# Causal attention in one kernel: another order of the items, the feed-forward work moved into the attention, another rule for the weighings

**Profiler page.** How to read it: one execution, slowest core, us unless ns; L and a number is a source line. 1 busy time by engine, 2 the same in 40 slices (tenths; PEclk the granted TensorE clock), 3 DMA queues, 4 the chain that set the end, 5 groups by cost and what they waited for, 6 DMA issues and landing times.

```text
span 1631.4 us, 35911 instructions
## 1 busy us (share of the span) xinstructions
PE 1515.6 (93%) x14514; PEld 529.4 (32%) x14514; DVE 1394.4 (85%) x1733; ACT 1220.8 (75%) x2448; POOL 102.2 (6%) x165
## 2 busy tenths in 40 slices
PE   5999888889898999999899999999999999999997
PEld 3556422223232232232233323233333323232333
DVE  6533578989999999999999999999899898989773
ACT  4440145758687887888798989989898888888775
POOL 0000020100000000000000000000000000001112
PEclk9999757989999999999999999999999999999999
DMA  4887200000000000000000000000100101010000
GB/s 131 186 187 189 95 11 7 10 6 7 6 7 1 7 7 1 7 7 1 6 1 7 2 7 2 6 7 2 32 3 5 32 7 32 2 32 2 28 27 28
DMA packets 49966, 46.64 MB, mean 29 GB/s; under 512 B 7558, under 2 KB 49416, under 8 KB 49800
## 3 DMA queue, kind: packets, MB, share of 16 engines
q1 hardware_dynamic: 48570, 43.21, 10.4%
q10 hardware_dynamic: 1234, 1.13, 0.2%
HBM read 27.28 MB, written 16.78 MB: 27 GB/s over the span
## 4 chain that ended last, share of the span: by engine, by line
PE 60%; DVE 21%; ACT 5%; issue 2%; POOL 0%; POOLq 0%; ACTq 0%
PE acc L944 26%; DVE maxes L1018 20%; PE s L927 15%; PE s L904 15%; ACT probs L983 5%; PE s L908 3%; PE s L917 2%; DVE mrows L1050 1%; DVE o_t L1056 0%; DVE negmax L1039 0%; DVE mparts L1045 0%; DVE mparts L1044 0%; POOL probs L1001 0%; DVE l_rec L1060 0%; DVE on L1069 0%
## 5 line engine op out<-in xcount | busy, mean ns | idle before, releaser
L983 ACT ACTIVATE probs<-s 128x512 f32<-128x512 f32 (+3 forms) x2304 | 1164.7, 559 | 268.0 <-PE s L927 230.4
L1018 DVE TENSOR_REDUCE maxes<-s 128x2 f32<-128x1024 f32 (+3 forms) x1152 | 1219.3, 1120 | 66.9 <-PE s L908 52.7
L944 PE MATMUL acc<-probs,v_sb 128*17 128x256 f32 (+2 forms) x8704 | 661.5, 384 | 0.8 <-DVE o_t L1056 0.5
L904 PE MATMUL s<-k_st,q_st 48*128 48x512 f16 (+3 forms) x2304 | 436.5, 374 | 41.9 <-DVE maxes L1018 35.3
L927 PE MATMUL s<-q_st,k_st 50*128 50x512 f16 (+3 forms) x2304 | 435.3, 371 | 43.1 <-ACT probs L983 39.3
L904 PEld LDWEIGHTS s<-k_st,q_st 48*128 48x128 f16 x2304 | 125.0, 93 | 437.0 <-issue 431.5
L944 PEld LDWEIGHTS acc<-probs,v_sb 128*17 128x17 f32 x8704 | 154.3, 96 | 261.9 <-issue 224.0
L927 PEld LDWEIGHTS s<-q_st,k_st 50*128 50x128 f16 x2304 | 111.9, 93 | 249.1 <-ACT probs L983 184.8
L1001 POOL TENSOR_SCALAR_AFFINE_SELECT probs<-probs 128x512 f32<-128x512 f32 x128 | 81.4, 636 | 823.0 <-ACT probs L983 823.0
L908 PE MATMUL s<-mask,ident_b 128*128 128x128 bf16 x512 | 77.1, 235 | 0.0
L754 PE MATMUL qk_ps<-xnT,wqkv 128*128 128x512 f32 x128 | 63.6, 651 | 6.3 <-DVE stage L691 6.3
(11 more groups left out here) (80 smaller groups left out, 329.7 us busy)
## 6 DMA issues: line engine op xcount, KB each, us to landing
x_sb<-in_x SPq DMA_DIRECT2D x16, 512.0 KB, 4.5
qk_parts<-stage SPq DMA_DIRECT2D x32, 256.0 KB, 3.4
k_st<-qk_parts SPq DMA_DIRECT2D x48, 128.0 KB, 5.2
q_st<-qk_parts SPq DMA_DIRECT2D x192, 32.0 KB
rest_scratch<-x_sb SPq DMA_DIRECT2D x8, 512.0 KB, 3.0
rest<-rest_scratch SPq DMA_DIRECT2D x8, 512.0 KB, 4.0
out<-rest SPq DMA_DIRECT2D x32, 128.0 KB, 1.7
q_st<-mrows SPq DMA_DIRECT2D x64, 4.0 KB
```

The source lines that it names most:

```text
L904: last = mm(s1[:, slot + par, 0:n], q_at(SK, par, m, r, t * P, P), k_at(SK, par, 2 * g + r, at, n), start=True, stop=kc is not None)
L944: last = mm(acc[32 * j:32 * j + VW, a:b], v_sb[:, kc * NT + i, g * J + j, :], probs[:, mu % PROBS, j, a:b], start=(pos == 0 and a == q0), ...
L983: nc.scalar.activation(probs[:, mu % PROBS, j, q0:CH], s2[:, e % SCORE_BANKS, q0:CH], ACT.Exp, scale=scale).then_inc(exp_done, 1)
L1018: v.tensor_reduce(out=dst, in_=s1[:, slot:slot + 2, 0:n], axis=AX.X, op=ALU.max).then_inc(s1_read, 1)
```

**Timings so far.**

| stretch, us | length | PE (TensorE) | DVE (VectorE) | ACT (ScalarE) |
|---|---|---|---|---|
| 0 to 180: first stage | 180 | 155.3 | 79.8 | 54.8 |
| 180 to 360 | 180 | 155.5 | 151.2 | 93.4 |
| 360 to 900 | 540 | 503.0 | 528.8 | 448.0 |
| 900 to 1500 | 600 | 584.8 | 551.8 | 532.2 |
| 1500 to 1632 | 132 | 116.9 | 82.8 | 92.5 |
| all | 1632 | 1515.6 | 1394.4 | 1220.8 |

**Reference program.**

```python
xn = layernorm(x)                                   # x: 1 x 4096 x 256, f32
# causal attention of 16 heads of 16
q, k, v = split(xn @ w_qkv)                         # each 4096 x 256
s = einsum('bhqd,bhkd->bhqk', q, k) / sqrt(16)
w = softmax(where(causal, s, -inf))
attn = einsum('bhqk,bhkd->bhqd', w, v) -> 4096 x 256 @ w_out
# feed-forward with one expert of 8, chosen from the means of xn and xn^2
base = xn @ base_W.T + base_b
h = relu(xn @ down_W[idx] + down_b[idx])            # 4096 x 64
y = (h @ up_W[idx] + up_b[idx]) @ conv_W[idx].T + conv_b[idx]
out = x + attn + base + y
```

**Change tried.** ORDER becomes: chunk 0 with all four head groups, then chunks 7, 6, ... 1 with all four. The loops that made base and feed-forward at the end of the first stage are gone; the same matmuls are 48 "fills" (a hidden piece of 256 rows, then two base pieces of 128 rows) that the plan places between maxima, scores and weighings. They use the three banks of the scores; ScalarE empties them, GpSimd adds x, and the sums go to `rest_scratch` over four buffers. xnT lives on in `late`, and the outputs `on` and `rest` take its place once it has been read. `probs` has 5 slots for 4. The plan foresees when banks come free, and weighs when ScalarE would otherwise wait for a slot, or when neither of the two feeds falls dry by it; a weighing that follows another is counted without the cost of a switch.

```diff
-ORDER = [(qc, g) for qc in range(NCH) for g in (0, 1)] + [(qc, g) for qc in range(NCH - 1, -1, -1) for g in (2, 3)]
+
+ORDER = [(qc, g) for qc in [0, *range(NCH - 1, 0, -1)] for g in range(NG)]
 N_ITEMS = len(ORDER)
 N_PAIRS = N_ITEMS // 2
 STEPS = [NT * (qc + 1) for qc, _ in ORDER]
 START = [sum(STEPS[:n]) for n in range(N_ITEMS + 1)]
 N_STEPS = START[-1]
-PROBS = 4
+PROBS = 5
+FEEDS = 4
+FT = 2
+FILLS = NT * NCH // FT
...
+FIRST = {p: next(o for o in range(N_PAIRS) if pair_chunk(o) == pair_chunk(p)) for p in range(N_PAIRS)}
+OUTS = [p for p in range(N_PAIRS) if FIRST[p] != p]
+
+
+def on_slots():
+
+    place, reader, open_places, count = {}, {}, [], 0
+    for p in range(N_PAIRS):
+        usable = [x for x in open_places if x[1] <= p - 4]
+        if usable:
+            open_places.remove(usable[0])
+            place[p], reader[p] = usable[0]
+        else:
+            place[p], reader[p] = count, None
+            count += 1
+        if p in OUTS:
+            open_places += [(place[FIRST[p]], p), (place[p], p)]
+    return place, reader, count
+
+
+ON_PLACE, ON_READER, ON_PLACES = on_slots()
...
+def last_fill(p):
+
+    return (ON_PLACE[p] + 1) * CH // (FT * P) - 1
...
-    score_latency = 175
+    score_latency = 165
     score_column = 0.417
-    row = 7
-    mask = 300
-    weigh_switch = 100
+    row = 17
+    mask = 150
+    weigh_switch = 80
     weigh_start = 130
-    exp_start, exp_column, exp_least = 100, 0.85, 220
-    max_start, max_column = 115, 1.04
+    exp_start, exp_column, exp_least = 121, 0.85, 220
+    max_start, max_column = 70, 1.04
     split, rows = 1500, 4000
     lead, ahead = 6500, 2000
-    take, invert, put = 710, 250, 710
+    take, invert, put = 640, 250, 640
     select, normalise = 650, 620
     add, project = 420, 1000
+    hidden, base, copy, sum = 950, 1300, 385, 740
     queries, rest = 9000, 8000
-    spare = 600
+    spare, late, store = 100, 500, 3000
...
+            drain_at, read_at, act_dry, dve_dry = [], [], free["act"], free["dve"]
+            for b in range(len(drained), len(placed)):
+                x = self.stream[b]
+                act_dry = max(act_dry, placed[b] + W.notice, 0 if x[0] is None else at(weighed, x[0] - PROBS))
+                act_dry += drain_time(x)
+                drain_at.append(act_dry)
+            for k in range(len(read), len(made)):
+                dve_dry = max(dve_dry, made[k] + W.notice) + read_time(self.units[k])
+                read_at.append(dve_dry)
...
+            if u:
+                unit_at = max(now, foreseen(read, read_at, len(made) - UNIT_SLOTS), ready)
+                unit_due = dve_dry - length - W.score_latency - W.notice
+            score_at, score_due = NEVER, NEVER
             if pair < 2 * N_STEPS and in_pace(pair):
-                score_at = max(now, at(exped, 2 * pair + 1 - SCORE_BANKS), rows.get(steps[pair // 2][0], NEVER))
-            weigh_at, piece, whole = NEVER, 0.0, 0
+                score_at = max(now, foreseen(drained, drain_at, len(placed) + 1 - SCORE_BANKS),
+                               rows.get(steps[pair // 2][0], NEVER))
+                score_due = act_dry - W.row - W.score_column * width[pair // 2] - W.score_latency - W.notice
...
-                piece = W.weigh_switch * in_row_tiles + W.weigh_start + 4 * W.score_column * whole / pieces
-
-
-            act_dry, dve_dry = free["act"], free["dve"]
-            for e in range(len(exped), len(scored)):
-                act_dry = max(act_dry, scored[e] + W.notice) + exp_time(e // J)
-            for k in range(len(read), len(made)):
-                dve_dry = max(dve_dry, made[k] + W.notice) + read_time(self.units[k])
+                piece = (W.weigh_switch + W.weigh_start) * in_row_tiles + 4 * W.score_column * whole / pieces
+                to_go = (step + PROBS) * J - len(exped)
+                weigh_due = free["act"] + to_go * exp_time(min(step + PROBS, N_STEPS) - 1) \
+                    - (pieces - part) * piece - W.score_latency - W.notice
...
-                score_first = act_dry <= dve_dry
+                score_first = score_due <= unit_due
             else:
                 score_first = score_at <= unit_at
             feed_at = score_at if score_first else unit_at
             behind = pair // 2 - step
-            weigh = weigh_at < NEVER and (
-                behind >= PROBS or (weigh_at <= feed_at and behind >= PROBS - 1) or
-                (weigh_at < feed_at and weigh_at + piece <= max(act_dry - W.spare if score_at < NEVER else 0, feed_at)))
+            done = weigh_at + piece
+            spared = (unit_at >= done or unit_due >= done - W.spare) and (score_at >= done or score_due >= done - W.spare)
+            weigh = weigh_at < NEVER and (behind >= PROBS or weigh_at >= weigh_due or
+                                          spared and (weigh_at < feed_at or not in_row_tiles and weigh_at <= now))
+
+            fill_at, fill = NEVER, None
+            if fillers:
+                fill = fillers[0]
+                length = W.hidden if fill[2] is None else W.base
+                fill_at = max(now, at(drained, len(placed) - SCORE_BANKS))
+                if fill[2] is None:
+                    fill_at = max(fill_at, at(drained, self.stream.index((None, fill[1] - 1, FT - 1))) if fill[1] else 0)
+                else:
+                    fill_at = max(fill_at, at(drained, self.stream.index((None, fill[1], None))))
+                    row = fill[1] * FT + fill[2]
+                    fill_at = max(fill_at, at(summed, row - FEEDS) + W.store if row >= FEEDS else 0)
+                done = fill_at + length
+                overdue = any(kind == "put" and last_fill(n) >= fill[1] for _, _, kind, n in duties) or \
+                    len(projections) > NT
+                if not (fill_at <= (weigh_at if weigh else feed_at) and (not weigh or behind < PROBS) and
+                        (overdue or (unit_at >= done or unit_due >= done - W.late) and
+                         (score_at >= done or score_due >= done - W.late))):
+                    fill_at = NEVER
...
+        self.hT = sb("hT", [R + 1, FT * P])
+
+        self.late = sb("late", [P, 2 * T])
+        self.xnT = self.late[:, :].rearrange("p (h t) -> p h t", h=2)
+        self.on = self.late[:, 0:ON_PLACES * CH].rearrange("p (s t) -> p s t", t=CH)
+        self.rest = self.late[:, ON_PLACES * CH:ON_PLACES * CH + REST_SLOTS * NT * C]\
+            .rearrange("p (s t n) -> p s t n", t=NT, n=C)
...
-            hidden(0)
-            for c in range(NCH):
-                if c + 1 < NCH:
-                    hidden(c + 1)
-                slot, loaded = x_slot(NCH + c)
-                dve.wait_ge(x_in[slot], loaded)
-                for t in range(NT):
-                    dve.wait_ge(ffn_ready, c * NT + t + 1)
-                    v.tensor_tensor(x_sb[:, slot, t, :], vb_ps[:, t, 0:C], x_sb[:, slot, t, :],
-                                    ALU.add).then_inc(ffn_added, 1)
...
+            def load_x_again(f):
+                wait(sp, feed_ready, f - FEEDS + 1)
+                sp.dma_start(x_again[:, f % FEEDS, :], io["x"][f * P:(f + 1) * P, :]).then_inc(x_in[f % FEEDS], DMA)
+
+            def store_feed(f):
+                sp.wait_ge(feed_ready, f + 1)
+                sp.dma_start(rest_d[f * P:(f + 1) * P, :], feed[:, f % FEEDS, :]).then_inc(feed_out[f % FEEDS], DMA)
...
+            def hidden(b, c):
+                wait(pe, drained, b + 1 - SCORE_BANKS)
+                for h in range(2):
+                    last = mm(s2[0:R, b % SCORE_BANKS, 0:FT * P], kept.wdown[:, h, :], kept.xnT[:, h, c * FT * P:(c + 1) * FT * P],
+                              start=(h == 0), stop=(h == 1))
+                last.then_inc(s2_ready, 1)
+
+            def base(b, c, t):
+                at = (c * FT + t) * P
+                pe.wait_ge(drained, max(b + 1 - SCORE_BANKS, PLAN.place[None, c, None] + 1))
+                for h in range(2):
+                    mm(s2[:, b % SCORE_BANKS, 0:C], kept.xnT[:, h, at:at + P], kept.wbase[:, h, :],
+                       start=(h == 0), stop=False)
+                mm(s2[:, b % SCORE_BANKS, 0:C], kept.hT[:, t * P:(t + 1) * P], kept.wuc[:, :],
+                   start=False, stop=True).then_inc(s2_ready, 1)
...
+            def take_hidden(b):
+                act.wait_ge(s2_ready, b + 1)
+                nc.scalar.activation(kept.hT[0:R, :], s2[0:R, b % SCORE_BANKS, 0:FT * P], ACT.Relu,
+                                     bias=kept.bdown[:, 0:1]).then_inc(drained, 1)
+
+            def take_base(b, c, t):
+                f = c * FT + t
+                act.wait_ge(s2_ready, b + 1)
+                wait(act, feed_out[f % FEEDS], f // FEEDS * DMA)
+                nc.scalar.activation(feed[:, f % FEEDS, :], s2[:, b % SCORE_BANKS, 0:C], ACT.Copy).then_inc(drained, 1)
...
+            def add_x(c, t):
+                f = c * FT + t
+                pool.wait_ge(x_in[f % FEEDS], (f // FEEDS + 1) * DMA)
```

(131 more changed lines are left out.)

161 lines of the change are left out of this document (67 added, 94 removed).

**Forecast.** TensorE was taken as the bound of the attention stage: 1360 us busy + 58 for fills - 27 for the clock = 1391, at 97% 1434; with 126 before and about 5 for start and tail, 1565 us, range 1532 to 1600.

**After the run.** The kernel now needs 1.0% less time.

The changed kernel takes 1617.97 us (median of 4 runs, 1611.75 to 1620.06) against 1633.97 us: a ratio of 0.9899, 95% interval 0.9863 to 0.9935. That is faster by 1%, 16 us, where 69 us were forecast. The profiled execution has a span of 1618.3 us (before 1631.4).

What follows compares the result with a forecast made beforehand.

Steps and rivals of the forecast that it cites:

- 27 us for the clock: Start of the attention stage: what the two slow windows would save at full clock, 27 us off TensorE's busy time.
- 5 more for the start and the tail: Start and tail of the attention stage: about 5 us added to the sum, TensorE having 50.56 of 62 us.
- the slow start: Small items from 180 to 260 us, TensorE clock 0.67 and 0.56; full clock would save 27 us.
- TensorE's share of its fullest window, 97%: TensorE's busy share from 1300 to 1500 us, 194.02 of 200; applied to 1391 us, it gave 1434.
- The rival: Attention start: fills return 58 us in full, clock stays 0.6, more switches; near 1650 us; slower by over 0.5%: chance 0.04.

**Why the prediction was wrong.**

The measured outcome has one main cause: **moving base and feed-forward made the attention start 43 us earlier and cost about 20 us in it, and the rest of the change, taken together, did not make the attention stage shorter.** Without the fills (base and feed-forward left out of the attention) the kernel took 1595.1 us and its attention stage 1451 us; before the change that stage took 1446 us. With them it takes 1476 us. So the spans go 1631.4 - 43 + 5 + 25 = 1618 us.

**The direction was right, the size was not.** 1565 us was forecast, with 1532 to 1600 us; 1618 us came.

**The step that failed: a sum from TensorE's busy time that took off 27 us for the clock and left 3% idle.** The forecast took TensorE's 1360 busy us after 180 us, took off 27 us for a clock that would recover, added 58 us for the fills and divided by 0.97: 1391 us busy and 43 idle, with 5 more for the start and the tail. In the changed kernel TensorE was busy 1418 us from 142 us to the end, which is 1360 + 58 with nothing taken off, and idle 58 us. So 27 us were missing in the busy time, 10 in the idle time (58 for 43 and 5) and 16 in the start: 53 us, the distance from 1565 to 1618.

The sum could have been doubted beforehand. Without the fills it makes (1360 - 27) / 0.97 = 1374 us of attention, 72 us less than before, and for all but the 27 us of the clock no part of the change was named that would bring them. They did not come: 1451 us, with TensorE busy 1366 and idle 85 us, where it had been busy 1357 and idle 89. Two assumptions were in it.

- *That the slow start would run at full clock.* The small items and the half clock merely moved. The new order begins with the four smallest items and then has the reductions of a whole item of chunk 7 to do before its first exponential. Without fills, from 190 to 230 us VectorE was busy all the time, ScalarE not at all, and TensorE was granted 0.50 of its clock. With fills the average from 142 to 300 us was 0.83, before the change 0.77 in the same stretch. Counted as the forecast counted it (busy time times the missing share of the clock, an estimate), the low clock cost 25 us there (of 147.52 busy) and 32 before (of 140.25): 7 us were won, not 27, and the fills, put at 64 us by their pieces, took up the rest. With half of each reduction left out the clock of that stretch was 0.94, and the same matmuls took 1399 busy us in place of 1418; with only the q loads of chunk 7 issued after the start it was 0.92 and they took 1412. What keeps the clock low there was not isolated.
- *That TensorE's share of its fullest window, 97%, holds for the whole stage and stays when work is moved.* It was 94% before, 96% with the fills and 94% without them. Nor does a change of work pass into time one to one: leaving out the mask matmuls, estimated at 50 us of TensorE's work, gave about 9 us, plus or minus 8. In the profiled run TensorE was busy 31 us less and idle 29 us more. From 300 to 1500 us its clock fell from 1.00 to 0.98; of some 40 us estimated for the 408 matmuls fewer there (11892 for 12300), 16.5 us went out of the busy time, and the missing clock, counted as above, makes 23 us. The Trainium skill warns of busy time in "Perfetto Trace Analysis", section "Identifying the Most-Contended Engine": matmul busy share "is not a good measure of how close you are to roofline". How close this kernel is to a roofline no run here shows.

**The start was put 16 us too early.** 126 us was forecast, 142 us came. The forecast looked at where the computing of the first stage ends, not at what the sync engine still has to issue. The new order brought 24 q loads, 11.16 us, ahead of the stage's end. Issued after it, the attention began at 131 us and the kernel took 1604.2 us, 0.5% less, plus or minus 0.5%.

**The fills cost less than they were charged, but that gain had been spent already.** The text said that they would lie beside the first big item's reductions, where there is room; the sum charged them in full (58 us, 60 at 97%). As busy time that was near: 1418 us with them, 1366 without, 53 us. But 27 us of it lay in time that TensorE had been idle, so they cost 25 us by the spans, 18 us (plus or minus 7) by the timed ratios. The forecast had taken this idle time out of the whole stage already, as the 97%.

**The rule was judged right; the order had no term of its own.** Forecast was about 10 us either way for rule and fifth slot. With the old rule for weighings put back the kernel took 1611.7 us (ratio 0.9881 against 0.9899, equal within 0.4%). With the old order put back it took 1606.9 us, the same as the new order once its q loads are out of the way (both 0.9849). The old order had made 198 exponentials by 300 us, the new one with the later loads 121, so a slow start in exponentials does not set the end by itself. The fifth slot, the new numbers in the plan's model and its foresight were not tried alone; with the fills out, they and order and rule together gave 1451 us against 1446. The rival, that the fills come back in full and the clock stays low through the start, was half true: the clock did stay low in the small items, and the fills came back by a third.

**What stays open** is what holds the middle at its pace. From 300 to 1500 us ScalarE was busy 1047 to 1052 of 1200 us in the changed kernel, without the fills, without the masks and with half of each reduction left out. VectorE is not the limit there (busy 722 of 1200 us in the last of these, with no gain of pace). TensorE, busy 97.6%, is the likeliest, but the mask matmuls, some 50 us of its work by estimate, were left out without a faster pace, in a run whose clock was also lower (0.98 for 1.00). That the plan fixes the order of TensorE's instructions, and so holds the pace, was not tried.

**What to carry to other kernels.**

When work is moved beside other work, charge it by the stretch where it will lie: here fills put at 64 us cost about 20 us, and in the stretch where most of them lie TensorE is half idle without them. Then ask the sum what it implies for the part that was not changed; here that part came out 5% shorter, less than half of it had a named reason, and with the fills left out none of it was measured. And when an order of items changes, look also at the queue that loads them: what it must issue before a stage may end is part of the path.

**What the hardware showed that was not expected.**

Where matmuls were added the clock was higher. From 200 to 230 us TensorE was granted 1.00 of its clock (2.4 GHz) with the fills and 0.50 (1.2 GHz) without them, when its records were busy 5.3 to 5.5 of each 10 us; VectorE, busy 10 of 10 us without them, was still busy 8.35 to 9.12. From 200 to 230 us this agrees with the Trainium skill, "TensorE: Matmul & The Clock Gate", section "Part 1: The HAM clock gate (the "warmup" mystery)": "the default state is throttled, and activity releases the throttle". Busy records alone did not bring the full clock, though: in the small items of the changed kernel they filled 10.00 of each 10 us at 0.50, with fills among them:

```profile
170.00:180.00 10.00, 10.00 (x64) 3.71 (x66) 4.48 (x13) 4.64 (x12) 1.99 (x3) 0.50 0.15 43
180.00:190.00 10.00, 10.00 (x60) 3.54 (x56) 6.90 (x13) 3.19 (x10) 2.00 (x3) 0.50 0.13 33
```

A lower clock was seen when matmuls were taken away. Without the mask matmuls the four runs took 1601.2, 1606.5, 1610.7 and 1618.1 us at mean granted clocks of 0.967, 0.964, 0.959 and 0.959, against 0.974 to 0.982 of the changed kernel with the masks (on another chip; on the same chip as the one without masks the kernel with half reductions had 0.984 to 0.987 and the kernel before 0.969 to 0.973). In the profiled run the busy time from 300 to 1500 us fell by 16.5 us (1154.18 for 1170.68) where some 40 were estimated, at a clock of 0.98 for 1.00; by that estimate part of what was saved on TensorE was given back by the clock. Why the clock was lower was not tried.

Before the start of the attention a q load of 32 KB held the sync engine's queue for 0.465 us (24 in 11.16 us), and a k load of 128 KB just as long (12 in 5.58 us): for these two the number of loads counted, not their bytes.

```profile
123.93 5.58 SPq L462 DMA_DIRECT2D k_st<-qk_parts  x12
```
